# Two rows of the last FFN layer in one PSUM bank instead of two

**Trace summary.** One profiled execution on the slowest core, in us unless ns is written; L12 is line 12 of the kernel. 1 busy time (PEld: TensorE's weight loads), 2 busy tenths in 40 slices (PEclk: granted clock), 3 DMA queues, 4 the chain that ended last, 5 costly groups with the idle time before them and its releaser, 6 DMA issues.

```text
span 1781.2 us, 39684 instructions
## 1 busy us (share of the span) xinstructions
PE 1721.5 (97%) x11078; PEld 1471.0 (83%) x11078; DVE 1319.0 (74%) x2803; ACT 1310.2 (74%) x3022; POOL 1098.3 (62%) x1647
## 2 busy tenths in 40 slices
PE   4599999999999999999999999999999999999998
PEld 3488888888888888888888888888888888888886
DVE  4877777777777777777777778777787777777763
ACT  3778777778777778777777777777777777777773
POOL 3567656667656667656657655656755656765652
PEclk7699999999999999999999999999999999999999
DMA  8644444444444544444544444444344454444420
GB/s 298 202 121 112 121 130 135 141 131 113 115 135 130 147 132 114 114 132 131 142 143 111 118 127 135 137 141 115 115 123 135 135 141 121 115 124 130 118 60 7
DMA packets 362523, 229.29 MB, mean 129 GB/s; under 512 B 274688, under 2 KB 332288, under 8 KB 360960
## 3 DMA queue, kind: packets, MB, share of 16 engines
q1 hardware_dynamic: 360336, 217.14, 43.4%
q10 hardware_dynamic: 2160, 11.81, 1.7%
HBM read 113.53 MB, written 41.94 MB: 87 GB/s over the span
## 4 chain that ended last, share of the span: by engine, by line
PE 92%; issue 2%; DMA 1%; DVE 1%; ACT 1%; POOL 1%; SPq 1%; POOLq 0%; ACTq 0%; DVEq 0%
PE ffn L984 71%; PE work L924 13%; PE s_bank L959 3%; PE pv L975 3%; PE work L1064 2%; SPq L357 0%; DMA q_saved<-q_parts 0%; DMA aw<-in_attn_w 0%; DMA xT<-in_x_T 0%; POOL hb L516 0%; ACT probs L824 0%; SPq L361 0%; DMA k_saved<-k_parts 0%; DVE full L654 0%; POOL ha L511 0%
## 5 line engine op out<-in xcount | busy, mean ns | idle before, releaser
L984 PE MATMUL ffn<-hb,W 128*128 128x512 f32 x2048 | 504.3, 399 | 1.3 <-POOL hb L516 1.3
L661 DVE TENSOR_REDUCE full<-ffn 128x256 f32<-128x512 f32 x512 | 349.5, 688 | 180.1 <-PE ffn L984 175.7
L984 PE MATMUL ffn<-ha,W 128*128 128x512 f32 x2048 | 479.9, 391 | 1.2 <-POOL ha L511 1.2
L984 PEld LDWEIGHTS ffn<-ha,W 128*128 128x128 f32 x2048 | 378.0, 188 | 80.9 <-POOL ha L511 2.4
L984 PEld LDWEIGHTS ffn<-hb,W 128*128 128x128 f32 x2048 | 375.2, 188 | 82.1 <-POOL hb L516 8.8
L824 ACT ACTIVATE probs<-probs,exp_bias 128x128 f32<-128x128 f32 x1024 | 320.3, 390 | 42.6 <-POOL exp_bias L479 41.5
L471 POOL TENSOR_TENSOR p_parts<-probs,p_parts 128x512 f16<-128x512 f32 x256 | 299.1, 1168 | 20.5
L984 PE MATMUL ffn<-x2T_hi,W 128*128 128x256 f32 x1024 | 260.2, 290 | 1.0 <-DVE x2T_lo L757 0.5
L516 POOL TENSOR_TENSOR hb<-full,hb 128x256 fp32r<-128x256 f32 x256 | 187.8, 739 | 112.4 <-ACT full L842 104.8
L984 PE MATMUL ffn<-x2T_lo,W 128*128 128x256 f32 x1024 | 254.3, 284 | 0.0
L842 ACT ACTIVATE full<-full,cols 128x256 f32<-128x256 f32 x512 | 253.2, 494 | 0.0
(11 more groups left out here) (86 smaller groups left out, 2432.5 us busy)
## 6 DMA issues: line engine op xcount, KB each, us to landing
k<-k_saved SPq DMA_DIRECT2D x256, 128.0 KB, 2.7
q<-q_saved SPq DMA_DIRECT2D x256, 128.0 KB, 2.7
k_saved<-k_parts SPq DMA_DIRECT2D x32, 512.0 KB, 2.9
q_saved<-q_parts SPq DMA_DIRECT2D x32, 512.0 KB, 2.9
wnat<-in_ffn_w ACTq DMA_DIRECT2D x11, 1024.0 KB, 6.4
xT<-in_x_T SPq DMA_DIRECT2D x32, 256.0 KB, 3.3
cT<-in_ctx_T SPq DMA_DIRECT2D x32, 256.0 KB, 3.4
x_in<-in_x SPq DMA_DIRECT2D x32, 256.0 KB, 3.6
```

Source lines behind the costliest of these rows:

```text
L661: dve.tensor_reduce(full[:, m % 4], src[:].rearrange("p (a t) -> p t a", a=2), AX_X, ALU.add).then_inc(done, 1)
L984: return pe.matmul(dst, w, h, **flags)
```

**Old kernel.**

| | before |
|---|---|
| median of 3 runs | 1784.91 us |
| profiled execution, its span | 1781.2 us |
| PE (TensorE matmul) busy | 1721.5 us, 97% |
| PEld (weight load) busy | 1471.0 us, 83% |
| DVE (VectorE) busy | 1319.0 us, 74% |
| ACT (ScalarE) busy | 1310.2 us, 74% |
| POOL (GpSimd) busy | 1098.3 us, 62% |
| chain that ended last, share of PE | 92% |

**Task.**

```python
def _L0_ffn_ref(x, w1_w, w1_s, w2_w, w2_s, h1_w, h1_s, h2_w, h2_s, w3_w, w3_s):
    ...
    h = jax.nn.silu(_tlin(x, w1_w, w1_s)) * _tlin(x, w2_w, w2_s)
    h = jax.nn.gelu(_tlin(h, h1_w, h1_s), approximate=False)
    h = jax.nn.gelu(_tlin(h, h2_w, h2_s), approximate=False)
    return _tlin(h, w3_w, w3_s)
x = x + jnp.tanh(g_xattn[0]) * _L0_xattn_ref(_layernorm(x, axis=-1), ctx_1024, ctx_1024, ...)
x = x + jnp.tanh(g_ffn[0]) * _L0_ffn_ref(_layernorm(x, axis=-1), ...)
```

**Change tried.** The two rows of L4 go to columns 0 to 255 and 256 to 511 of one bank, the one of use 3 x 8 + 1. The uses on either side of it in the rotation are skipped, so a block still has 27 uses. The first matmul alone carries `start`, the last alone `stop`, and L4 is signalled once. Step y is one operation of 512 columns where it was two of 256, and stands in the list where y.0 stood; everything else keeps its place. The waits of `before_ffn`, of ScalarE and of GpSimd count accordingly.

```diff
--- before.py
+++ after.py
@@ -48,7 +48,7 @@
     w2.4 w2.5 b2.6 w2.6 b2.7 w2.7 a2.5 a2.6 PV.5 O.0 m.6 m.7 i.6 L3.4 L3.5 nh.1 p.5 kr.0+ D.4 b3.0 nm.0 nm.1 a2.7
     q.1+ st+ b3.1 b3.2 e.6 L3.6 nh.2 PV.6 to.0 PV.7 o.0 V+ b3.3 w3.0 i.7 To.1 w3.1 e.7 D.5 mv b3.4 L3.7 a3.0 a3.1
     b3.5 a3.2 nh.3 qw+ O.1 L4.0 S.0+ D.6 b3.6 L4.1 p.6 a3.3 p.7 S.1+ nm.2 n2.0 nm.3 w3.2 a3.4 a3.5 v+ D.7 b3.7 a3.6
-    kr.1+ X2.0 to.1 sy o.1 s.0+ n2.1 w3.3 a3.7 m.0+ x2.0 qr.0+ qr.1+ i.0+ X2.1 x2.1 rx+ e.0+ y.0 L4.2 z.0 z.1 y.1
+    kr.1+ X2.0 to.1 sy o.1 s.0+ n2.1 w3.3 a3.7 m.0+ x2.0 qr.0+ qr.1+ i.0+ X2.1 x2.1 rx+ e.0+ L4.2 y.0 z.0 z.1
     L4.3 s.1+ m.1+ lr+
 """)
 MISC_WORK = ("To", "O", "X2", "Q", "K", "V")
@@ -278,9 +278,9 @@
             wait(eng, s, per * (n + ahead) + more)
 
 
-        FFN_USES = 3 * KF + 1 + ROWS
+        FFN_USES = 3 * KF + 3
         assert FFN_USES % 3 == 0
-        L2_USE, L3_USE, SKIPPED_USE, L4_USE = KF, 2 * KF, 3 * KF, 3 * KF + 1
+        L2_USE, L3_USE, L4_USE = KF, 2 * KF, 3 * KF + 1
 
         def ffn_bank(u):
             return u % 3
@@ -296,12 +296,11 @@
                 wait(eng, l1_full, KF * j + (u + 1))
             elif u < L3_USE:
                 wait(eng, l2_sum, KF * j + (u - L2_USE + 1))
-            elif u < SKIPPED_USE:
-                wait(eng, l3_sum, KF * j + (u - L3_USE + 1))
-            elif u == SKIPPED_USE:
-                wait(eng, l3_sum, KF * j + KF)
+            elif u == L4_USE:
+                wait(eng, y_scaled, j + 1)
             else:
-                wait(eng, y_scaled, ROWS * j + (u - L4_USE + 1))
+                unused = 3 if u >= 3 * KF else 0
+                wait(eng, l3_sum, KF * j + (u - unused - L3_USE + 1))
 
 
         @block.sync
@@ -531,7 +530,7 @@
                             .then_inc(rstd2_ready, 1)
                     if kind == "z" and ffn_on:
 
-                        wait(pool, y_scaled, ROWS * j + k + 1)
+                        wait(pool, y_scaled, j + 1)
                         wait(pool, x1_moved, 16 * (j + 1))
                         pool.tensor_tensor(y[:, k], y[:, k], x1_prev[:, k], ALU.add).then_inc(y_ready, 1)
                     if kind == "rx" and here:
@@ -722,11 +721,11 @@
                     if kind == "w3" and ffn_on:
                         lows(j, k, l3_hi, ha_hi, ha_lo, l3_lo)
                     if kind == "y" and ffn_on:
-                        use = ffn_bank(L4_USE + k)
-                        wait(dve, l4_ready, ROWS * j + k + 1)
+                        wait(dve, l4_ready, j + 1)
 
                         wait(dve, y_stored, 16 * j)
-                        dve.tensor_tensor(y[:, k], ffn[use][:, 0:E], s3_tg[:], ALU.mult)\
+                        dve.tensor_tensor(y[:], ffn[ffn_bank(L4_USE)][:].rearrange("p (b e) -> p b e", b=ROWS),
+                                          s3_tg[:].unsqueeze(1).broadcast_to([P, ROWS, E]), ALU.mult)\
                             .then_inc(y_scaled, 1)
                     if kind == "o" and here:
                         use = step_bank("O", k)
@@ -852,7 +851,7 @@
 
                         wait(act, l1_full, j * KF + k + 1)
                         if k == 0:
-                            wait(act, l4_ready, ROWS * j)
+                            wait(act, l4_ready, j)
                         act.activation(ha_hi[:, k], full[:, k % 4], ACT.Copy).then_inc(l1_hi, 1)
                     if kind == "a1" and ffn_on:
                         use = ffn_bank(k)
@@ -1029,19 +1028,19 @@
                         if kind == "L4" and ffn_on:
 
                             if k == 0:
-                                for b in range(ROWS):
-                                    before_ffn(pe, j, L4_USE + b)
+                                before_ffn(pe, j, L4_USE)
                             for kt in (2 * k, 2 * k + 1):
                                 if kt % 2 == 0:
                                     wait(pe, l3_lo, PAIRS * j + kt // 2 + 1)
                                 for b in range(ROWS):
-                                    dst = ffn[ffn_bank(L4_USE + b)][:, 0:E]
+                                    dst = ffn[ffn_bank(L4_USE)][:, b * E:(b + 1) * E]
                                     for i, part in enumerate((ha_hi, ha_lo)):
                                         last = mm(dst, part[:, kt, b * P:(b + 1) * P],
                                                   W[:, W3_AT + kt * E:W3_AT + (kt + 1) * E],
-                                                  start=kt == 0 and i == 0, stop=kt == KF - 1 and i == 1)
-                                    if kt == KF - 1:
-                                        last.then_inc(l4_ready, 1)
+                                                  start=kt == 0 and i == 0 and b == 0,
+                                                  stop=kt == KF - 1 and i == 1 and b == ROWS - 1)
+                            if k == KF // 2 - 1:
+                                last.then_inc(l4_ready, 1)
                         if kind == "S" and here:
                             scores(blk, k)
                         if kind == "PV" and here:
```

**Predicted.** TensorE was taken to bound the kernel, busy 97% of the span. Of the 0.48 us stop, 0.28 us a block was to reach the end, 32 x 0.28 = 9 us, giving 1776 us, range 1770 to 1783.

**Outcome.** Run time stayed within half a per cent, down by 0.21%.

The median of 17 runs is 1780.57 us (1777.51 to 1783.0), against 1783.95 us for 17 runs of the kernel before (1781.22 to 1789.4). The ratio is 0.9979, 95% interval 0.9972 to 0.9986. That is 3.7 us less (0.0021 x 1784), where 9 us were forecast.

A forecast was written before the change was run, and what follows sets the result against it.

The forecast's parts named there:

- The stop goes, 0.48 us in each block: Start of the last FFN layer: with one bank its wait for the eighth sum goes, 15.5 us over 32 blocks.
- x2n bounds what is left of it: Second transpose of x2n: not all the gain passes, since x2n comes from VectorE behind the mask of the first scores.
- x2n comes 0.28 us earlier, between 0.21 and 0.33: VectorE before the second x2n transpose: mask and x2n move forward at most 0.33 us; gain 0.28 us a block.
- TensorE comes to the transpose earlier by the whole idle time of the loads: Second x2n transpose: TensorE arrives earlier once the 0.48 us stop goes; its loads there already stand 0.21 us.
- The later scaling is off TensorE's path if the next block's second matmul group has slack: Next block's second matmul group: waits for both rows, scaled by 935.87, loads at 936.13, so 0.26 us slack left.
- The sum: Whole block: 0.28 us gained in each of 32 blocks, 9 us in all, the scaling itself gaining almost nothing.

**Why the prediction was right in direction and too large.**

The kernel became 3.7 us faster (ratio 0.9979, interval 0.9972 to 0.9986), where 9 us were forecast. The main cause of the gain is that the last FFN layer needs one bank and so no longer waits for the eighth sum of the layer before. With that wait alone put back, the changed kernel took 1786.11 us and was slower than the one before, by 0.19%. With the wait taken away in the old kernel, two banks and two operations kept and row 0 merely taken ahead of row 1, it took 1777.89 us, 0.31% less than before.

The gain is small for two reasons. Of the 0.48 us a block that the stop gives up, 0.19 get past the second transpose of x2n, the normalised input of the FFN, where 0.28 were forecast; and the later scaling of the last layer's result, put at nothing, costs 0.06.

- **The stop goes, 0.48 us in each block: right.** From the projection ahead of it to the last layer's first matmul the block took 1.21 us before and 0.73 after; the idle time of that layer's weight loads fell from 17.5 to 1.7 us. That the size fits is in part luck: the 15.5 us that were divided by 32 blocks are 29 waits of the loads, of 0.53 us each.
- **x2n bounds what is left of it: right.** In the changed kernel the chain that ended last runs from the projection through its statistics, the mask of the first scores and x2n back to TensorE, and the next matmuls of the last layer start 0.31 us after x2n's end in both kernels. GpSimd's root is not what x2n waits for: it ends 0.16 us before x2n starts, and VectorE stood idle for it ahead of x2n in only 2 of 64 cases. In a kernel whose second x2n row waited for neither its own root nor the mask, the stretch with this wait took 1.80 us in place of 2.19, and the time fell to 1769.44 us.
- **x2n comes 0.28 us earlier, between 0.21 and 0.33: this step failed, it is 0.19 us.** The mask had stood idle for 0.33 us, and that was taken as room. But the last of the statistics ends 2.56 us after the projection's start in both kernels, and with its scores there in time the mask still starts 0.12 us behind it, where it started 0.31 behind it before. The mask and x2n therefore move by 0.19 us, less than the lowest value given.
- **TensorE comes to the transpose earlier by the whole idle time of the loads: wrong by 0.09 us, at no cost.** The projection's matmuls went on through most of that idle time: before, they ended at 929.86 (928.78 + 1.08), and the matmuls themselves stood 0.15 us where the loads had stood 0.55. In the changed kernel the layer's loads start at 877.75 while the projection runs to 878.12, and from the layer's first matmul to the scores it takes 1.14 us instead of 1.05. The Trainium skill, Perfetto Trace Analysis, section Tensor Engine Instruction (MATMUL, LD_WEIGHTS), says that weight loads can be pulled ahead of matmuls still in flight and that a matmul's end is estimated; the trace agrees on the loads, which start 0.37 us ahead of the projection's end. Since x2n sets what comes next, these 0.09 us only make the wait at x2n shorter: it grew by 0.20 us (from 1.99 to 2.19), and 0.48 - 0.09 - 0.20 is the 0.19 above.
- **The later scaling is off TensorE's path if the next block's second matmul group has slack: this step failed too, it named the wrong wait.** That group never waited. Only the length of the scaling and the wait directly on it were compared. In two banks, row 0 is signalled two matmuls before the layer's end; in one bank both rows are signalled at the end. The scaling starts 0.24 us later against the next block (0.42 us instead of 0.18 after its first loads), and its 0.69 us instead of 0.76 give only 0.07 of that back. VectorE runs without a pause from there through two masks and a maximum to the product that frees the fourth group's bank, which had no slack, so TensorE stands there: 0.06 us a block. With only the first scaling held back to the end in the old kernel, that stretch grew by 0.12 us and the time by 0.27%; with a mask put ahead of the scaling in the changed kernel, the stretch was back at its old 1.23 us.
- **The sum:** forecast 0.28 us a block; measured 0.19 - 0.06 = 0.13 by stretches and 0.121 by the whole block, over 31 periods 3.8 us.
- **1780.57 us** lies in the range of 1770 to 1783 us that was given, but that range ended within 1 us of the old kernel's 1783.95, and the gain is under half of the forecast.

Moving that mask ahead left the timed result unresolved (0.9983, interval 0.9973 to 0.9992, against 0.9979): 0.05 us a block is below what these runs can tell. Whether row 0 could be scaled early in the shared bank wasn't tried: the Trainium skill, PSUM — Partial Sum Buffer, section PSUM bank collisions raise a hardware error, says that two engines on one bank and partition quadrant collide even at disjoint columns, and no run here shows it.

**What to carry to other kernels.**

Price a stop of TensorE from start to start of its matmuls on either side, in the two kernels or in a block without the stop; the idle time of weight loads was above that price in each place here (1.29 us against 1.04 in the last block, 0.21 against 0.06 behind a projection). Joining two results in one bank joins their signals too: ask when the first part could be read before, and follow the reader's queue to the next thing that TensorE needs from it, not only to the operation itself. When a wait goes, list the chains that start ahead of it and don't move with it, since they are what ends next: here the gain was what the last operation of such a chain moved, 0.19 of 0.48 us. Idle time ahead of an operation is not all room: here the mask started 0.31 us behind the statistics before and still 0.12 behind them after.

**What was not expected of the hardware.**

A load wait in the profile can be worth a fraction of its size. The new waits on VectorE's product were 6.7 us in total and cost 0.06 us a block, some 2 us; with the first scaling held back in the old kernel they were 8.5 us and cost 3.8. In both kernels the wait stands behind a projection whose four matmuls take 1.03 us (388 to 389 ns each by the profile, where those of the FFN with as many columns take some 290), and in the block shown that projection runs to 887.25 (886.22 + 1.03) while the loads behind it come at 887.05; so a part of the wait lies under matmuls that are still running. And one scaling of 512 columns out of PSUM took 0.69 us, two of 256 back to back 0.76: so the second operation added 0.07 us and not its own 0.42.
